# Two adapted layers and a routed mixture on one core: the LoRA factors by one load over all partitions, and a new order of the opening

**Trace summary.** The page is one execution under the profiler, slowest core; times in us unless marked ns, Lnnn a source line. Parts: engine busy times, 40 slices in busy tenths (PEclk is TensorE's granted clock), DMA queues, the critical chain, the costliest instruction groups (busy, mean ns, idle before and its releaser), DMA issues.

```text
span 138.9 us, 1894 instructions
## 1 busy us (share of the span) xinstructions
PE 119.7 (86%) x702; PEld 102.3 (74%) x702; DVE 83.6 (60%) x171; ACT 56.7 (41%) x94; POOL 23.8 (17%) x30
## 2 busy tenths in 40 slices
PE   6999988899640039999999999999999699999992
PEld 2578857689430039898989899999996678778891
DVE  0759486499867100898669896166972657540761
ACT  3158381797995007419861853133033011022000
POOL 2017885042038810041000000000000000000000
PEclk9999999999985556999999999999999999999999
DMA  4898899917378999979771000000000000000582
GB/s 148 244 405 280 238 362 413 415 41 216 151 215 239 242 300 416 398 182 216 274 254 52 0 0 0 0 5 0 0 0 0 0 5 0 0 0 0 196 328 81
DMA packets 8360, 21.95 MB, mean 158 GB/s; under 512 B 1152, under 2 KB 1536, under 8 KB 8352
## 3 DMA queue, kind: packets, MB, share of 16 engines
q1 hardware_dynamic: 5728, 12.40, 27.9%
q0 software_dynamic: 2624, 9.44, 19.7%
HBM read 18.64 MB, written 3.19 MB: 157 GB/s over the span
## 4 chain that ended last, share of the span: by engine, by line
PE 63%; DMA 20%; POOL 4%; issue 3%; ACT 2%; DVE 2%; SPq 2%; POOLq 0%
PE bank L835 57%; DMA b<-b_rows 7%; DMA w_in<-in_W,rows_i 6%; DMA w_in<-in_W 4%; PE bank L872 2%; POOL w_in L338 2%; DMA b_rows<-c_lo 2%; POOL s_c L354 1%; ACT a L418 1%; SPq L293 1%; POOL x_in L353 1%; PE bank L1088 1%; PE bank L843 1%; DVE c_lo L747 0%; DVE a L678 0%
## 5 line engine op out<-in xcount | busy, mean ns | idle before, releaser
L835 PE MATMUL bank<-c_hi,w_hi 128*128 128x256 f32 x64 | 18.9, 295 | 9.3 <-DMA b<-b_rows 9.3
L338 POOL DMA_INDIRECT w_in<-in_W,rows_i x16 | 17.5, 1094 | 37.3 <-DVE w_lo L535 17.6
L535 DVE TENSOR_TENSOR w_lo<-w_in,w_hi 128x1024 fp32r<-128x1024 f32 x16 | 19.3, 1221 | 6.9 <-ACT w_hi L385 6.8
L835 PEld LDWEIGHTS bank<-c_hi,w_hi 128*128 128x128 f32 x64 | 12.9, 202 | 9.7 <-issue 9.6
L835 PE MATMUL bank<-c_lo,w_hi 128*128 128x256 f32 x64 | 18.7, 293 | 0.0
L835 PE MATMUL bank<-c_hi,w_lo 128*128 128x256 f32 x64 | 18.7, 291 | 0.0
L385 ACT CAST w_hi<-w_in 128x1024 fp32r<-128x1024 f32 x16 | 16.2, 1055 | 5.8 <-DMA w_in<-in_W,rows_i 5.8
L586 DVE SCALAR_TENSOR_TENSOR x_in<-bank,middle_t,x_in 128x256 f32<-128x256 f32 x16 | 7.0, 479 | 17.1 <-PE bank L835 17.1
L835 PE MATMUL bank<-m_hi,x_hi 128*128 128x512 f32 (+1 forms) x36 | 13.9, 386 | 0.0
L835 PE MATMUL bank<-w_hi,x_hi 128*128 128x512 f32 x32 | 13.2, 414 | 0.0
L835 PE MATMUL bank<-m_lo,x_hi 128*128 128x512 f32 (+1 forms) x36 | 13.2, 368 | 0.0
(11 more groups left out here) (179 smaller groups left out, 242.2 us busy)
## 6 DMA issues: line engine op xcount, KB each, us to landing
w_in<-in_W SPq DMA_DIRECT2D x5, 512.0 KB, 6.7
x_in<-in_x SPq DMA_DIRECT2D x4, 512.0 KB, 9.9
out_dram<-w_in SPq DMA_DIRECT2D x7, 256.0 KB, 2.5
be<-be_rows SPq DMA_DIRECT2D x4, 280.0 KB, 5.5
b<-b_rows SPq DMA_DIRECT2D x4, 256.0 KB, 5.6
w_in<-in_W SPq DMA_DIRECT2D x1, 1024.0 KB, 5.0
w_in<-in_W SPq DMA_DIRECT2D x2, 256.0 KB, 2.9
b_rows<-c_lo SPq DMA_DIRECT2D x1, 512.0 KB, 2.9
```

The lines of the kernel that those rows point to most:

```text
L338: nc.gpsimd.indirect_dma_start(w_in[:, slot, half * h:half * (h + 1)], None, W0, row).then_inc(w_landed[b][h], 16)
L535: nc.vector.tensor_tensor(part(w_lo[:, b % 2], h), raw(b, h), f32(part(w_hi[:, b % 2], h)), ALU.subtract).then_inc(w_lo_done, 1)
L835: ins = mm(o, st, mv, start=start and n == 0, stop=stop and n == len(parts) - 1)
```

**Old kernel.**

| | us |
|---|---|
| runs of the kernel before, median of 3 | 141.63 |
| lowest and highest | 141.28 to 142.21 |
| the profiled execution | 140.82 |
| its span, first to last instruction | 138.9 |
| PE busy in the span | 119.7 (86%) |
| DVE busy | 83.6 (60%) |
| ACT busy | 56.7 (41%) |
| moved by DMA | 21.95 MB |

**Computes.**

```python
# layer 0: x = x + ffn0(cond0(x))
c0 = einsum('bsi,boi->bso', x, W0[id0])                 # one 512x512 matrix of 8 per batch
y  = einsum('bsd,od->bso', c0, W1) + bias               # shared matrix
lo = einsum('bsr,bor->bso', einsum('bsd,brd->bsr', c0, A0[adapter]), B0[adapter])
x  = x + y + where(seg > 0, lo, 0)                      # LoRA of rank 16, adapter from lora_start_indices

# layer 1: x = x + ffn1(cond1(x))
h  = x @ W2.T + bias2 + scale[id1] * (x @ A1[id1].T) @ B1[id1].T
H  = h @ W3.T + b3;  z = h @ A                          # rank 32
weights = soft top-2 gate over 8 experts, from H[..., :8] and z @ L.T, at every second token
x  = x + H + ((z * (weights @ L)) @ Bmat) * 0.5
```

**Patch.** Second factors. Batches and ranks are ordered on the 128 partitions by (which of the pair, rank, pair), pair fastest, where they were ordered by (pair, which of the pair, rank) before; the ids are sent in that order and DVE works out the new row numbers (`adapter_rows`). `turn_rows` sorts the columns back by pair as it writes to PSUM. With that a pair's numbers lie together in DRAM, and each of the 4 times 32 partitions reads one run of 4 x 512 numbers. The parts are written out in `G` copies by two stores (hi three times from a repeated source, lo once) and come back by one DMA over 128 partitions. The four groups change places: lo is now the fourth of the second factors, the third of the masked low-rank products (`REST`) and the first of `a0` and `a1`. `be` and `bes` are one tile of 512 + 48 columns. `small_parts` moves into the room of `be`.

Loads. The first W0 no longer waits for W23(2); its row numbers are made one step earlier on DVE. x(1) goes behind W1. The small load for L times A goes first.

Order. L times A is multiplied ahead of the first `m_chunk`, with five warm-up products where there were eight. On ACT the cast of `b0` moves up to right behind `b1_hi`, `w_high(2)` ahead of `be`'s cast, `a0`'s cast ahead of `save_c0(1)`. On DVE the low part of `b0` moves up in the same way, `w_low(2)` and `be`'s low part stand ahead of the two `ae` steps. On PE the small products and the turn of the `a1` rows move from behind `layer_a(1)` to behind `turn_c0(1)`.

The core of the diff:

```diff
 # SP
+            sp.dma_start(late_t[0:R, 0:width(AL)], al).then_inc(al_landed, 16)
             sp.dma_start(w_in[:, 0, D:2 * D], W23[0][:, D:2 * D]).then_inc(w23_landed[0], 16)
...
             load_x(0)
-            load_x(1)
...
             for h in range(2):
                 sp.dma_start(w_in[:, slot, half * h:half * (h + 1)],
                              W1[:, half * h:half * (h + 1)]).then_inc(w1_landed[h], 16)
+            load_x(1)
...
+            def spread(parts, rows, stored):
+                src = f32(parts[:, 0]).unsqueeze(1).to_broadcast([P, G - 1, parts.shape[-1]])
+                sp.dma_start(rows[0:G - 1].rearrange("g p d -> p g d"), src).then_inc(stored, 16)
+                sp.dma_start(rows[G - 1], f32(parts[:, 1])).then_inc(stored, 16)
+            def gathered(rows):
+                return rows.rearrange("g (k i) d -> (g k) (i d)", i=NP)
...
-            sp.dma_start(b0_rows, f32(b0_parts)).then_inc(b0_stored, 16)
+            spread(b0_parts, b0_rows, b0_stored)
...
-            for g in range(G):
-                at = slice(2 * RANK * g, 2 * RANK * (g + 1))
-                src = b0_rows.rearrange("(i k) t d -> k i t d", k=2 * RANK)[:, :, B_PART[g]]
-                sp.dma_start(f32(b0[at]), src).then_inc(b0_landed, 16)
+            sp.dma_start(f32(flat(b0[:])), gathered(b0_rows)).then_inc(b0_landed, 16)
...
 # POOL
             pool.wait_ge(rows_done, 1)
-            pool.wait_ge(w23_landed[2], 16)
             load_w(0)
...
             load_w(1)
+            pool.wait_ge(adapters_done, 2)
...
 # ACT
             nc.scalar.copy(flat(b1_hi), bank[7][:]).then_inc(b1_hi_done, 1)
+            act.wait_ge(g0_landed, 16)
+            nc.scalar.copy(b0_parts[:, 0], rows0[:, D:2 * D]).then_inc(b0_hi_done, 1)
             w_high(1)
...
 # DVE
+            dve.wait_ge(b0_hi_done, 1)
+            nc.vector.tensor_tensor(b0_parts[:, 1], rows0[:, D:2 * D], f32(b0_parts[:, 0]),
+                                    ALU.subtract).then_inc(b0_done, 1)
             w_low(1)
             x_low(1)
+            w_low(2)
...
 # PE
-            for _ in range(8):
+            for _ in range(5):
                 mm(bank[5][:], warm[:], warm[:].unsqueeze(1).to_broadcast([P, C, P]), start=True, stop=True)
+            pe.wait_ge(al_landed, 16)
+            for c in range(C):
+                last = mm(bank[4][:, NE * c:NE * (c + 1)], a_t[:, c], l_t, start=True, stop=True)
+            last.then_inc(al_ready, 1)
```

More of the change, by code:

```diff
@@ L299, in _ @@
             sp.wait_ge(bes_done, 1)
-            sp.dma_start(be_rows[:, :, 0:D], f32(be_parts)).then_inc(be_stored, 16)
-            sp.dma_start(be_rows[:, :, D:], f32(bes_parts[:])).then_inc(be_stored, 16)
+            spread(be_parts, be_rows, be_stored)
             sp.wait_ge(a1_ready, 1)
@@ L304, in _ @@
             sp.wait_ge(be_stored, 32)
[L305 to L308, removed]
+            sp.dma_start(f32(flat(be[:])), gathered(be_rows)).then_inc(be_landed, 16)
             sp.wait_ge(w_hi_done, 2 * W3_AFTER + 2)
@@ L663, in _ @@
             nc.vector.tensor_tensor(ae_f[:], aet[:, :, NS:], ae_f[:], ALU.add).then_inc(ae_summed, 1)
-            dve.wait_ge(be_hi_done, 1)
-            nc.vector.scalar_tensor_tensor(be_parts[:, 1], bank[4][:], s_c[:], f32(be_parts[:, 0]), ALU.mult,
-                                           ALU.subtract).then_inc(be_done, 1)
-            w_low(2)
+            dve.wait_ge(a0_hi_done, 1)
+            nc.vector.tensor_tensor(a0[:, :, 0], pairs(bank[6][:]), f32(a0[:, :, 1]), ALU.subtract).then_inc(a0_done, 1)
             c0_low(0)
+            for h in range(2):
+                dve.wait_ge(w1_hi_done, h + 1)
+                nc.vector.tensor_tensor(part(w1_lo[:], h), raw("w1", h), f32(part(w1_hi[:], h)),
+                                        ALU.subtract).then_inc(w1_lo_done, 1)
+            c0_low(1)
             dve.wait_ge(bes_saved, 1)
@@ L676, in _ @@
                                     ALU.add).then_inc(bsm_step, 1)
-            dve.wait_ge(a0_hi_done, 1)
-            nc.vector.tensor_tensor(a0[:, :, G - 1], pairs(bank[6][:]), f32(a0[:, :, 0]),
-                                    ALU.subtract).then_inc(a0_done, 1)
-            dve.wait_ge(b0_hi_done, 1)
-            nc.vector.tensor_tensor(b0_parts[:, 1], rows0[:, D:2 * D], f32(b0_parts[:, 0]),
-                                    ALU.subtract).then_inc(b0_done, 1)
-            for h in range(2):
-                dve.wait_ge(w1_hi_done, h + 1)
-                nc.vector.tensor_tensor(part(w1_lo[:], h), raw("w1", h), f32(part(w1_hi[:], h)),
-                                        ALU.subtract).then_inc(w1_lo_done, 1)
-            c0_low(1)
             for i in range(1, NP):
@@ L979, in _ @@
             pe.wait_ge(g0_landed, 16)
-            turn_rows(bank[6], rows0[:, 0:D]).then_inc(a0_ready, 1)
+            turn_rows(bank[6], rows0[:, 0:D], True).then_inc(a0_ready, 1)
             layer_a(1)
-            pe.wait_ge(b2_lo_done, 1)
-            parts = []
-            for c in range(C):
-                parts += [(b1_hi[:, c], small_parts[:, c]), (b1_lo[:, c], small_parts[:, c, 0:NS])]
-            wide(bank[7], 0, parts)
-            product(bank[7][0:2 * NS, 2 * NS:2 * NS + 2],
-                    [(small_parts[:, c], b2_parts[:, c]) for c in range(C)]).then_inc(smalls_ready, 1)
             turn_c0(0)
-            turn_rows(bank[5], rows1[:, 0:D]).then_inc(a1_ready, 1)
             for i in range(1, NP):
@@ L994, in _ @@
                     turn_c0(1)
+                    pe.wait_ge(b2_lo_done, 1)
+                    parts = []
+                    for c in range(C):
+                        parts += [(b1_hi[:, c], small_parts[:, c]), (b1_lo[:, c], small_parts[:, c, 0:NS])]
+                    wide(bank[7], 0, parts)
+                    product(bank[7][0:2 * NS, 2 * NS:2 * NS + 2],
+                            [(small_parts[:, c], b2_parts[:, c]) for c in range(C)]).then_inc(smalls_ready, 1)
+                    turn_rows(bank[5], rows1[:, 0:D], True).then_inc(a1_ready, 1)
                 layer_low0(i - 1)
```

129 lines of the change are left out of this document (66 added, 63 removed).

**Outcome.** The edit saved 5.6% of the run time.

The changed kernel takes **134.18 us** (median of four runs, 132.75 to 135.51); the kernel before took 141.67 beside it (141.28 to 142.21). The ratio is 0.9435, 95% interval 0.9352 to 0.9518. The forecast was 133.1, range 129.5 to 137.0, "faster" at 0.94. Ratios leave out runs that lie over 1.5% above the fastest of their kernel, medians take in all runs.

The account below looks back on a forecast made before the run. The late load of layer 0's second factors was taken to bound the kernel; first `layer_b` 10.0 us earlier, less 1.5 for the clock, gives 8.5: 140.82 to 132.3, or 133.1 on the median's scale, range 129.5 to 137.0.

Parts of the forecast that it names:

- What bounds the kernel: PE before the first `layer_b`: 9.3 us wait on `b<-b_rows`, the late load of layer 0's second LoRA factors.
- POOL's queue: W0 gathers on POOL: first at 6.1, 3.8 us earlier; g0 issued at 15.4, landing at 23.7 after 8.3 us.
- the gathers only queue earlier: Rival on POOL's gathers: g0 lands at 26.2, not 23.7; ACT's chain slips 2.5; gain 6.0, time 135.6; chance 0.12.
- signs of being wrong: PE waiting for `b`, gaps behind 46 us, ACT standing for x(1) or g0 beyond 24.5, first `layer_b` well off 47.0.
- Second factors: Cast and subtraction of `b0` done at 24.8; stored and loaded back by 38, so the 9.3 us wait goes.
- The upper bound: Second factors' round trip at the loaded pace: store 22.0, load 11.0, landing at 57.8.
- the slower rival: Written-out factors' round trip at the loaded pace: landing 57.8 against 50.8, costing 6.9, time 148.5; chance 0.04.
- The new wait on `ae_f`: PE before `turn_c0(0)`: stands 2.7 us for the summed `ae`, which DVE finishes at 33.1.
- The chain to `low`: ACT and DVE from `a1`'s cast at 38.45 to `low0_low(0)` at 43.8; PE waits 3.0 us inside `layer_b(0, 0)`.
- The clock: PE's clock falling: one spell of 1.5 us charged for the 3.0 us gap, none for the 2.7; bounds 0 and 3.9.
- both gaps bring the clock down: Rival on PE's clock: both new gaps pay, 3.9 instead of 1.5; gain 6.1, 135.5; chance 0.23 including a late W0 set.
- Costed at nothing: L times A first, fewer warm-up products, x(1) behind W1, doubled `be` store, W0(4), DVE's integer steps: no net cost charged.

Follow-up runs that it names:

- e1: Kernel before with only the cast of `b0` and its low part moved up: 134.32 us, ratio 0.9474.
- e12: Changed kernel measured again, unaltered, beside three other runs on one chip: 135.08 us (131.77 to 136.81).
- e8: Changed kernel with `ae` steps ahead of `w_low(2)`, `low0` saves ahead of W0(3)'s split, `b0`'s cast behind `save_c0(0)`, its low part behind `w_low(1)`: 131.48 us.
- e2: Changed kernel with the first W0 gather again held until W23(2) has landed: 137.95 us, ratio 0.9811.
- e3: Changed kernel with DVE's `ae` steps put back ahead of `w_low(2)` and `be`'s low part: 133.55 us, too scattered for a ratio.
- e4: Changed kernel with `low0_high(0)` ahead of `w_high(3)` on ACT and `low0_low(0)` ahead of `w_low(3)` on DVE: 132.24 us, ratio 0.9402.
- e6: Changed kernel with twelve matmuls of zeros ahead of the first `turn_c0`: 136.3 us (132.5 to 138.28).
- e9: Changed kernel with `b0`'s cast moved behind `save_c0(0)` and its low part behind `w_low(1)`: 134.27 us.
- e11: Changed kernel with `ae` steps and `low0` saves earlier, `b0`'s cast behind `w_high(1)` and `ae_rows`, two single stores and four loads: 131.63 us, ratio 0.9402.
- e7: Changed kernel with each part stored once and four loads of 256 KB to 32 partitions each, `be` likewise: 135.69 us.
- e10: Kernel before with `b0`'s cast and low part moved up and the first W0 gather not held: 132.48 us, ratio 0.9469.

**Why the prediction was right, and where it was off.**

- **What bounds the kernel: right.** The load of `b` set the end, and e1 shows that its early cast alone gives the gain.
- **POOL's queue: nearly.** First gather at 6.1 forecast, 5.78 measured (6.78 in e12). g0 issued at 15.4 forecast, 13.80 measured; its 8.3 us under way became 10.4. So it landed at 24.2 (23.7 forecast), only 3.3 earlier than before though issued 5.4 earlier. The rival "the gathers only queue earlier" (26.2 and 135.6) holds in part in the first execution and nearly in full in e12 (26.94 and 135.45). Of the 2.3 us between the two issues of g0, 1.0 is the landing of `early_t`, which the prediction took to be fixed but for one DMA issue, and 1.3 are POOL's longer issues. ACT standing for g0 beyond 24.5, as in e12, was one of the prediction's own signs of being wrong.
- **Second factors: right.** Stored 11.2 earlier, landed at 34.8 (38 forecast; even below the lower bound of 35.5, as the store was done in 4.5 us where the bound has 5.7). The upper bound and the slower rival were far off here, but e8 shows a quarter of the store at 9.1 us, so the row of 11.0 was a fair neighbour.
- **The new wait on `ae_f`: right.** 2.63 measured, 2.7 forecast; `ae` done at 33.5 (33.1).
- **The chain to `low`: its length right, its start late.** From the cast of `a1` to the end of `low0_low(0)` 5.36 us (5.35 forecast), the wait 3.05 (3.0). But the cast started at 40.47 instead of 38.45: 0.5 from the turn's start (33.62 against 33.1), 1.2 from the lowered clock between the two turns (4.57 us, 3.35 at full clock by the earlier trace rows), and 0.3 from there to the cast.
- **The clock: the step that was mis-sized.** It charged one spell at 1.5, for the gap before `low`, and none for the gap before the first `turn_c0`. Both fell. The second cost 1.6: 0.8 in `layer_b`'s last 14 products (45.89 to 48.38 is 2.49, forecast 1.7) and 0.8 until the next turn (7.15 us, 6.33 in the kernel before). The first cost the 1.2 above, half of the 2.4 allowed for it, as the clock came back within `layer_a(2)`. The 2.4 was itself short: by the earlier trace rows these twelve products take 2.86, so twice their time is 2.9 more.
- **The sum.** 10.0 - 0.5 - 1.2 - 0.3 - 1.6 = 6.4, against 6.36 measured at the second turn and 8.5 forecast. The median fell by 7.5. So the profiled execution is the rival "both gaps bring the clock down" (135.5) in mechanism, at about half of that gap's price; the median lies between it and the forecast. Part of the nearness is luck: for the profiled execution the sum gives 132.3, and it took 134.34, 2.0 more; the 0.8 added because the earlier profiled execution ran below its median brought 133.1 nearer to 134.18, but this one ran 0.16 above its median.
- **Costed at nothing: not so.** By e2 against e1 the rest of the change costs about 3.6 us without the earlier W0, though L times A, x(1) and the warm-up products were each given cover. The two new waits are part of it, and those the prediction had; e3 undoes one piece and settles nothing, and the other pieces were not tried one by one.

The Trainium skill, "TensorE: Matmul & The Clock Gate", section "HAM oscillation — how this bites in real kernels", tells of a kernel in which each wait between bursts sends the clock back to half. Those waits are mostly longer than the gaps here; that both of these must pay "by that rule" was more than the page says. The changed kernel's two gaps (2.63 and 3.05 us) agree with it; e4's gap of 2.63 us, as long as the changed kernel's, did not bring the clock down.

**What to carry to other kernels.**

When a long wait is removed, work out the chain that was hidden under it as a chain of its own, with its own waits and its own first cause; here that cause was g0's gather, which a small table landing 1 us later and slower issues moved by 2.3 us. Undo the parts of a bundle one by one, in both directions: moving one cast was enough for the whole gain, a second part was worth some 3 to 5 us inside the order it came with and about as much as that order cost, and a third (the single load) seemed of use only after PE had become early enough to want it. Keep the lowered clock as a term with its own chance for each gap, since executions differ in it.

**What was not expected of the hardware.**

- **Equal gaps, unequal clock.** The granted clock in windows of PE's timeline (from:to, us, PE busy and its instructions, clock, DMA share, GB/s), of the changed kernel and then of e4, both around a gap of 2.63 us:

```profile
33.00:36.00 3.00, 2.38 (x8) 0.51 0.93 345
36.00:40.00 4.00, 4.00 (x27) 0.94 0.69 250
```

```profile
33.00:36.00 3.00, 1.67 (x10) 1.00 0.97 384
36.00:40.00 4.00, 4.00 (x31) 1.00 0.84 294
```

  In the first the clock is at 0.51, in the second at 1.00. In e6 a gap of 3.06 us (before `low`, at 48.97) was followed by products at full clock as well. In e9 the clock fell only 1.2 us after a gap of 2.99: the turn at 34.47 still took 0.63, the products from 35.64 on up to 0.63 each. Between 2.6 and 3.1 us the gap's length did not decide it; what does was not found.
- **One load against four.** 1 MB in one load over 128 partitions took 4.7 to 7.7 us in eight profiled executions; four loads of 256 KB in the same queue took 11.1 in e11, and 11.2 in the kernel before (in e1, e7 and e10 no landing is known, as PE did not wait). At these times that is 223 GB/s at best, and 94. The Trainium skill, "SBUF — State Buffer", section "Door 1: The DMA port swizzle", gives 189 GB/s for a transfer of 1 MiB to 32 partitions and 328 for one to all 128. The traces agree in direction, with lower rates, beside other traffic; the number of partitions, the number of transfers and that traffic were not separated.
- **A DMA issue on POOL varies.** The issue of one gather took 0.94 in most rows and 1.97 in some, within one program and between executions of it; each long one holds the gathers behind it by a microsecond.
